# Reordering the last six units of a recommender kernel: transposes, filler matmuls and one copy

### What is the reference?

```python
B, F, V, E = (2048, 26, 12500, 16); D1, D2 = (64, 32)
f_ix = jnp.arange(F)[None, :]
linear_term = fm_bias + lin_w[f_ix, idx].sum(axis=1)
e = fm_emb[f_ix, idx]; s = e.sum(axis=1)
fm_out = linear_term + 0.5 * ((s * s).sum(axis=-1) - (e * e).sum(axis=(1, 2)))
d = dnn_emb[f_ix, idx].reshape(B, F * E)
h = jax.nn.relu(d @ W1 + b1)
h = jax.nn.relu(h @ W2 + b2)
dnn_out = (h @ W3 + b3)[:, 0]
comb = jnp.stack([fm_out, dnn_out], axis=1)
return jax.nn.sigmoid((comb @ Wf + bf)[:, 0])
```

### What does the change do?

On PE, five filler calls (`stay_busy`) are taken out of the last six units, `third(BEYOND)` moves behind two transposes, and two transposes each move ahead of a `first`: tile 14's direct part ahead of `first(NEAR + 2)`, and the last field ahead of `first(N - 2)`. On ACT, the copy of the direct fields becomes a function of its own, `put`, and is called for tile 14 ahead of the sigmoid of the part before, and for tile 15 ahead of the sigmoid of tile 14. The sigmoid of the part before (`end_third(BEYOND)`) moves behind the copies of units NEAR + 1 and NEAR + 2.

```diff
@@ PE @@
             first(NEAR - 1)
-            pe.wait_ge(x_kept, NEAR - 1)
-            stay_busy(2, xt[NEAR % 2])
             turn(NEAR)
             second(BEYOND)
             first(NEAR)
-            third(BEYOND)
-            pe.wait_ge(x_kept, NEAR)
-            stay_busy(1, xt[(NEAR + 1) % 2])
             turn(NEAR + 1)
             turn(NEAR + 2)
+            third(BEYOND)
             first(NEAR + 1)
+            turn(N - 3)
             first(NEAR + 2)
-            turn(N - 3)
-            stay_busy(1)
             first(N - 3)
             stay_busy(1)
             second(len(PARTS) - 2)
...
             third(len(PARTS) - 2)
             stay_busy(2)
             turn(N - 2)
-            stay_busy(1)
+            turn(N - 1)
             first(N - 2)
-            turn(N - 1)
-            stay_busy(1)
             first(N - 1)
@@ ACT @@
-            def keep(k):
-                kind, n, visits = UNITS[k]
+            def put(k):
+                kind, n, _ = UNITS[k]
                 if kind == "direct":
...
                     nc.scalar.copy(direct_wide[:, t:t + tiles, DIR.start:DIR.start + w * E].rearrange(
                         "p t (i e) -> p t i e", e=E), direct[:, t:t + tiles, 0:w, DNN]).then_inc(direct_put, 1)
-                    rows, width = D_ROWS, tiles * P
+
+            def keep(k):
+                kind, n, visits = UNITS[k]
+                if kind == "direct":
+                    rows, width = D_ROWS, PIECES[n][1] * P
...
             for k in range(NEAR):
+                put(k)
                 keep(k)
...
             end_second(BEYOND)
-            end_third(BEYOND)
             keep(NEAR + 1)
             keep(NEAR + 2)
+            put(N - 3)
+            end_third(BEYOND)
             keep(N - 3)
             end_first(len(PARTS) - 2)
             end_second(len(PARTS) - 2)
+            put(N - 2)
             end_third(len(PARTS) - 2)
             keep(N - 2)
             keep(N - 1)
```

More of the change, by code:

```diff
@@ L1011, in third, with stay_busy @@
                 last.then_inc(logit_done, 1)
-            def stay_busy(n, where=tables):
+            def stay_busy(n):
                 for _ in range(n):
-                    nc.tensor.matmul(where[:], lhsT=ones_b[:], rhs=to_slot[:, 0:512 // P, :].rearrange("p s c -> p (s c)"),
+                    nc.tensor.matmul(tables[:], lhsT=ones_b[:], rhs=to_slot[:, 0:512 // P, :].rearrange("p s c -> p (s c)"),
                                      start=True, stop=True)
```

### What does the profiler show before the change?

One profiled execution on the slowest core, in us unless ns is written; L12 is line 12 of the kernel. 1 busy time (PEld: TensorE's weight loads), 2 busy tenths in 40 slices (PEclk: granted clock), 3 DMA queues, 4 the chain that ended last, 5 costly groups with the idle time before them and its releaser, 6 DMA issues.

```text
span 146.5 us, 2592 instructions
## 1 busy us (share of the span) xinstructions
PE 81.9 (56%) x458; PEld 55.6 (38%) x460; DVE 113.9 (78%) x423; ACT 33.9 (23%) x75; POOL 103.5 (71%) x120
## 2 busy tenths in 40 slices
PE   0001000003203030699799499899997999599882
PEld 0000000002202020567576376586665776356441
DVE  3599999999999999999995697977949966273311
ACT  3300000000000000143333134444433443243331
POOL 5887777777777777777777777777777777777300
PEclk9999999999999999999999999999999999999999
DMA  3233211111111111111111111111111111110100
GB/s 74 19 53 67 45 14 18 15 12 15 14 15 15 19 15 14 17 14 19 14 15 15 15 19 14 14 14 16 14 14 14 16 19 18 19 13 12 12 0 7
DMA packets 8113, 2.82 MB, mean 19 GB/s; under 512 B 6247, under 2 KB 8071, under 8 KB 8093
## 3 DMA queue, kind: packets, MB, share of 16 engines
q0 software_dynamic: 3392, 1.80, 11.4%
q10 hardware_dynamic: 2928, 0.44, 1.7%
q1 hardware_dynamic: 1773, 0.38, 1.6%
HBM read 2.60 MB, written 0.01 MB: 18 GB/s over the span
## 4 chain that ended last, share of the span: by engine, by line
POOL 62%; issue 21%; PE 9%; DMA 3%; ACT 2%; DVE 1%; POOLq 0%; DVEq 0%
POOL direct L433 36%; POOL pool L433 26%; PE sums L987 2%; DMA direct<-in_rows,direct_row 2%; DMA idx_first<-in_r_idx 1%; PE xt L944 1%; ACT x L1094 1%; PE sums L971 1%; PE xt L932 1%; PE end_bank L1009 1%; PE tables L1015 1%; PE end_bank L1001 1%; ACT h L1099 1%; ACT ends L1105 1%; PE xt L1015 0%
## 5 line engine op out<-in xcount | busy, mean ns | idle before, releaser
L433 POOL DMA_INDIRECT direct<-in_rows,direct_row x60 | 58.0, 967 | 19.0 <-issue 18.0
L433 POOL DMA_INDIRECT pool<-in_rows,pool_row x45 | 42.5, 946 | 13.7 <-issue 13.7
L944 PE MATMUL xt<-to_sample,pool 128*114 128x256 f32 x106 | 28.3, 390 | 3.2 <-DVE pool L826 3.2
L1094 ACT COPY x<-xt 114x512 f32<-114x512 f32 (+3 forms) x37 | 19.1, 520 | 39.6 <-PE xt L944 25.7
L987 PE MATMUL sums<-x,w_win 114*82 114x256 f32 x106 | 27.6, 380 | 0.4 <-ACT x L1094 0.2
L805 DVE TENSOR_SCALAR to_sample<-tables,sample 128x256 f32<-128x256 f32 x53 | 25.1, 474 | 0.0
L944 PEld LDWEIGHTS xt<-to_sample,pool 128*114 128x114 f32 x106 | 17.6, 177 | 10.2 <-issue 5.5
L987 PEld LDWEIGHTS sums<-x,w_win 114*82 114x82 f32 x106 | 15.6, 151 | 6.7 <-ACT x L1094 1.3
L857 DVE TENSOR_SCALAR fm_line<-sums,fm_scale,fm_shift 18x256 f32<-18x256 f32 (+1 forms) x9 | 4.6, 512 | 12.2 <-PE sums L971 3.5
L820 DVE TENSOR_TENSOR pool<-tables,pool 128x192 f32<-128x192 f32 (+1 forms) x27 | 9.4, 350 | 5.9 <-issue 2.8
L1084 ACT COPY direct_wide<-direct 128x128 f32<-128x128 f32 (+2 forms) x9 | 2.6, 289 | 49.2 <-issue 48.6
(11 more groups left out here) (152 smaller groups left out, 117.3 us busy)
## 6 DMA issues: line engine op xcount, KB each, us to landing
direct<-in_rows SPq DMA_DIRECT2D x288, 0.1 KB
direct<-in_rows ACTq DMA_DIRECT2D x96, 0.1 KB
direct<-in_rows,direct_row POOLq DMA_INDIRECT x60, 2.5
pool<-in_rows,pool_row POOLq DMA_INDIRECT x45, 2.5
w_win<-in_W ACTq DMA_DIRECT2D x17, 24.0 KB
idx<-in_r_idx SPq DMA_DIRECT2D x1, 208.0 KB, 3.3
w_rows<-in_W SPq DMA_DIRECT2D x1, 88.0 KB
single_at<-single_byte SPq DMA_DIRECT2D x3, 0.5 KB, 2.5
```

Source lines behind the costliest of these rows:

```text
L433: nc.gpsimd.indirect_dma_start(out=rows, out_offset=None, in_=rows_dram, in_offset=bass.IndirectOffsetOnAxis(ap=numbers, axis=0)).then_inc ...
L944: last = nc.tensor.matmul(xt[k % 2][0:X_ROWS, j * SPAN:(j + 1) * SPAN], lhsT=pool[:, v, TURN], rhs=to_sample[:, m % AHEAD, j, :], start=Tr ...
L1094: nc.scalar.copy(x[k % 2][0:rows, 0:width], xt[k % 2][0:rows, 0:width]).then_inc(x_kept, 1)
```

### How fast was the old version?

| | before |
|---|---|
| median of 3 runs | 148.09 us (147.61 to 148.43) |
| profiled execution: time, span | 148.22 us, 146.5 us |
| PE busy | 81.9 us, 56% |
| DVE busy | 113.9 us, 78% |
| POOL busy | 103.5 us, 71% |
| ACT busy | 33.9 us, 23% |
| chain that ended last | POOL 62%, issue 21%, PE 9%, DMA 3%, ACT 2%, DVE 1% |

### What was expected?

GpSimd's gathers bound it until about 126 us, then PE, ACT and DVE in PE's program order; last_field's landing sets the end. 148.1 - 2.1 = 146.0 us, a little lost in new waits: 146.1 us, range 145.4 to 147.2.

### What happened to the run time?

The kernel now needs 1.2% less time.

| | before | after |
|---|---|---|
| median, first chip, 6 runs each | 148.05 us | 146.50 us (145.57 to 147.01) |
| ratio, 95% interval | | 0.9884 [0.9843, 0.9925] |
| profiled execution: time, span | 148.22, 146.5 us | 146.81, 145.1 us |
| PE / DVE / POOL / ACT busy | 81.9 / 113.9 / 103.5 / 33.9 us | 80.7 / 114.1 / 103.0 / 33.8 us |
| start of the last gather (last_field) | 136.31 us | 135.78 us |

The kernel is faster, by about 1.6 us on this chip. The last three rows of the table divide the 1.4 us by which the span is shorter. The last gather started 0.53 us earlier. From there to the last sigmoid it is 6.19 us instead of 8.20, a gain of 2.01 us. And the store behind the sigmoid took 1.1 us longer.

What follows compares the result with a forecast made beforehand.

Steps and rivals of the forecast that it cites:

- The gap at the end, and its size: Last field's transpose, at 141.26 us, could start at about 139.1; this lag of PE, some 2.1 us, can be won back.
- tile 15's copy on ACT: Tile 15's direct copy, no longer behind the sigmoid, waits only for its landing, at about 137.6 us.
- Tile 14's first product 1.5 to 1.8 us earlier: On PE, tile 14's first product, at 137.37 us before, comes 1.5 to 1.8 us earlier.
- The first: Behind unit NEAR - 1 on PE, two filler matmuls come off the path, about 0.4 us.
- The second term: Between unit NEAR and the next transpose, the third layer's part and one more filler come out, about 0.8 us.
- The third: Tile 14's transpose and copies go under other products; no size of its own was given.
- The rest of the tail follows at the old distance: Behind the last field's transpose, copy, product, three layers and store follow at the old distance.
- The rival, a fallen clock: PE loses its clock; matmuls behind 130 us take twice as long, about 149 us in all; chance of slower 0.05.

### Why was the prediction right, and where it was off?

The forecast was 146.1 us with a range of 145.4 to 147.2, from a gain of 2.1 us at the end; 146.50 us was measured, and 148.05 before. That the time came so close is partly luck. Between the two profiled executions the end behind the last gather won 2.01 us, as forecast; the output store then lost 1.1 us, and an earlier start of the last gather, which the change hardly made, gave 0.53. The forecast had neither of the last two, and together they leave 1.4 us.

**Main cause.** At the end PE no longer runs 2 us behind the data. From the start of the last gather to the last sigmoid the kernel takes 6.19 us where it took 8.20. It is the new orders that do most of it: with them alone, and every filler kept, the kernel took 146.40 us against 147.54 on a second chip (ratio 0.9924). PE's last stretch, from tiles 12 and 13's transposes to the last sigmoid's end, was 15.76 us instead of 17.09. With the fillers alone taken out it took 148.04 us on that chip, 0.3% slower than before.

**The gap at the end, and its size: right.** The prediction read that the last field's transpose stood 2.1 us behind its data and that its landing would set the end. In the trace after, DVE waits 0.7 us for that landing, ends the squares at 138.61 us, and the transpose starts at 138.76. PE ends the transpose before it at 138.63, so the two are nearly level: the chain that ended last still runs through PE, 0.02 us behind the data. The prediction also had tile 15's copy on ACT wait only for its landing. In the trace after it ended at 137.50 us and bounded nothing: tile 15's transposes started at 138.25, behind tile 14's third layer and two fillers in PE's order.

**Tile 14's first product 1.5 to 1.8 us earlier: oversized.** In trace time it came 1.69 us earlier, but 0.53 of that is the earlier gather. It came 1.16 us earlier against the last gather (1.06 us behind its start before, 0.10 us ahead of it after). The sum had three terms. The first was 0.4 us of filler ahead of the transposes of unit NEAR, the first of the last six units, and it gave 0.14. DVE ends the squares of that unit at 129.15 us in the trace after, and the transposes start at 129.40, 2.53 us behind the start of tiles 12 and 13's transposes; before they started at 130.09, 2.67 us behind. Most of the filler stood in time in which PE would have waited anyway. This size isn't fixed: with the fillers alone taken out, where DVE ended these squares at 128.97 us, the same place gave 0.36 us. The second term, 0.8 us from there to the next unit's transposes, was right (3.48 us before, 2.69 after). The third, tile 14's transposes and copies under other products, had 0.3 to 0.6 us left for it by the forecast, and gave 0.2 (3.80 us from the next unit's transposes to tile 14's first product before, 3.59 after). The third layer's part, which the second term counts as won, was only moved into this stretch, and the chain that ended last still passes through its 0.53 us there. The shortfall didn't matter, since the last field's data was not ready before PE was.

**"The rest of the tail follows at the old distance": right up to the last sigmoid, wrong in the store.** From the last field's transpose to the last sigmoid's end it is 3.21 us, and was 3.25 before. The store is the step that failed. It landed 2.6 us after its issue instead of 1.5. The forecast counted the fillers as PE time alone and not as instructions. In all three traces with six matmuls fewer than before, a 16 KB instruction packet, most likely of PE's program, started within half a microsecond of the store's issue, and the store took 2.2 to 2.6 us. In all five traces with as many PE instructions as before or more, the packet started 1.6 to 3.7 us ahead of it, and the store took 1.5 us. Eight filler matmuls put in early, where PE idles, moved the packet 3.4 us ahead of the store and brought the 1.5 us back, and the median went from 146.95 to 146.14 us on the second chip. The Trainium skill ("Runtime: NRT & Kernel Launch", "Instruction fetch mechanics") calls crossing such a block mostly hidden; beside the last store it goes with 0.7 to 1.1 us here. How the packet holds up the store was not shown. When the changed kernel was run again, the store's bytes had moved by 144.25 us and its landing still came at 145.1, so the time of its transfers doesn't explain all of it.

**The rival, a fallen clock: it didn't decide, but it is there.** The prediction feared that PE, with longer gaps, would lose its clock and the time would be about 149 us. In the first trace after, the granted clock stayed at 1.00 (2.4 GHz) until 142.9 us, when PE had done its work; its last matmul ended at 141.7. With the fillers alone taken out it fell to 0.50 (1.2 GHz) at 142.44 us, and the third layer took 0.2 us longer. A larger fall came elsewhere: in four of the eight traces the clock was at 0.50 for 3.4 to 6.8 us around 82 to 88 us, around an idle time of PE that the change leaves as it was. When the changed kernel was run again, with the longest such fall, PE came 1.55 us later to tiles 12 and 13's transposes, measured against the last gather, and the end behind that gather took 7.29 us instead of 6.19.

**What the fillers are worth.** On top of the orders their removal took another 0.66 us off PE's last stretch (15.76 to 15.10; 14.63 in the two later traces without them, where PE came later), while alone it took 0.22, with the 0.2 us of the fallen clock in it. Alone, the last three fillers left idle time in which PE waited 0.35 us for a copy on ACT: a filler costs time only where the work behind it stands ready. The longer store takes the gain back, so the changed kernel run again (146.95 us) was no faster than the orders alone (146.40 us). With eight fillers early and the store at 1.5 us again it took 146.14 us, and the intervals of these last two ratios overlap.

**What stays open.** The gain was 1.2% on the first chip and 0.4% on the second, and the intervals don't touch. The store's loss is in both. The clock's fall near 82 us was in the one trace of the second chip and not in that of the first, but it doesn't explain the difference by itself. That execution had a mean granted clock of 0.967 and took 147.36 us; the other three on that chip, at 0.983 to 0.993, took 146.44 to 146.97 us, where those of the first, at 0.985 to 0.995, took 145.57 to 147.01. The kernel before moved too: it was 0.5 us faster on the second chip, and in its seven executions there a mean clock of 0.98 (147.46 to 147.73 us) or 1.00 (147.23 to 147.60 us) made little difference. The cause of the chips' difference stays open.

### What carries over to other kernels?

At the end of an in-order kernel, compare when the last data is ready with when its first consumer starts; that distance is what reordering can win, and it is gone once the consumer waits for the landing. Put transposes whose data is ready in front of products that wait for another engine's copy. And count instructions as well as time: taking filler out can move the points at which instruction packets are fetched, so look in the DMA windows for what then runs beside the last store.

### What did the runs show of the hardware that was not expected?

- A 16 KB instruction packet, most likely of PE's program, beside the 8 KB output store goes with a landing of 2.2 to 2.6 us instead of 1.5. It came in the three traces with fewer PE instructions than before, and not with the fallen clock: a store at a clock of 0.50 throughout landed in 1.5 us.
- In four traces the PE clock fell to 1.2 GHz around the end of an idle time of PE near 80 us, which was 2.38 to 2.56 us long there; in the four others it was 2.37 to 2.41 us long and the clock stayed. In the longest of these falls the transposes behind the idle time took 2.02 us instead of 1.09.
